# Attention over paged keys: keys kept as turned and read strided by the scores, probabilities turned before the scores, 0/1 masks, more work on VectorE

### What does this kernel compute?

```python
q, k, v = x @ Wq.T, x @ Wk.T, x @ Wv.T              # 8 query heads, 4 key heads of 32
q, k = rope(rms(q) * (1 + q_gain), pos), rope(rms(k) * (1 + k_gain), pos)   # pos = kv_len + t
k_blocks[blk, :, off], v_blocks[blk, :, off] = k, v  # blk by the table, 16 positions a block
scores = (q . k_all) * 256 ** -0.5
allowed = (kpos <= pos) & (kpos > pos - 128)
p = softmax(where(allowed, scores, -inf))
x = x + (p . v_all) @ Wo.T
x = x + weights[subject].T @ x + bias[subject]       # over the token axis
```

### Which lines change?

Six things are done together. (1) `kT` holds the turned keys as offset, block, batch, the order in which they stand in PSUM, and the scores read them with a stride. The value copies go through the same bank in the order of the destination. (2) TensorE turns the probabilities of pair n-2 before the scores of pair n, and VectorE copies them before the row minima. (3) The masks are 0 or 1, by comparison: GpSimd writes the last 48 columns, VectorE the first 128, two pairs ahead. The scores are small by a factor of 2**-80 and `row_min` multiplies by the query norm over it, spread to the rows by a product (`norm`). (4) `keep` is applied in the merge on VectorE; GpSimd's pass over the old rows is gone. (5) The swapped half of both rotations is on VectorE. (6) `rebuild` takes 64 rows at a time, the table loads are split over two queues, the mask limits come after the gathers, the first scratch store of the keys goes in two halves, and the shares of `copy_turned` differ.

```diff
-        kT = sb("kT", [P, B, NPOS])
+        kT = sb("kT", [P, BLOCK, NPOS // BLOCK, B])
-        "rpos": FAR * np.tile(np.arange(WRAP) % NPOS, (P, 1)),
+        "rpos": np.tile(np.arange(NPOS), (P, 1)),
...
-        dve_kinds = {"q": (0, 2), "k": (0, 2), "main": (0, 2, 4, 6)}
+        dve_kinds = {"q": (0, 1, 2, 3), "k": (0, 2), "main": (0, 2, 4, 6), "v": (1, 3), "norm": (0,)}
...
-            dst = kT[:, :, 64 * tile:64 * tile + nj * BLOCK] if kind == "k" else vTt[:, 0:B, 0:TAIL] if tile == 2 else vT[:, :, 64 * tile:64 * tile + 64]
-            return copy(dst.rearrange("p b (j o) -> p o j b", o=BLOCK)[:, 4 * q:4 * q + 4], src)
+            if kind == "v":
+                dst = vTt[:, 0:B, 0:TAIL] if tile == 2 else vT[:, :, 64 * tile:64 * tile + 64]
+                return copy(dst.rearrange("p b (j o) -> p b j o", o=BLOCK)[:, :, :, 4 * q:4 * q + 4], src.rearrange("p o j b -> p b j o"))
+            return copy(kT[:, 4 * q:4 * q + 4, 4 * tile:4 * tile + nj, :].rearrange("p o j b -> p o (j b)"), src.rearrange("p o j b -> p o (j b)"))
...
-                nc.gpsimd.tensor_tensor(old, old, keep[:, :].unsqueeze(2).broadcast_to([NENT, BLOCK, P]), ALU.mult).then_inc(kept, 1)
...
+            for n in range(NPAIR):
+                nc.gpsimd.tensor_scalar(mask[:, n, P:NPOS], C[:, COLS["rpos"][0] + P:COLS["rpos"][1]], upper[:, n:n + 1], None,
+                                        ALU.is_gt).then_inc(tail_mask_ready, 1)
...
-                dve.wait_ge(comp_done, k + 1)
-                rows = dst[0:NENT, 2, 512 * k:512 * k + 512]
-                v.tensor_tensor(rows, PB[0:NENT, 4 + k, :], rows, ALU.add).then_inc(merged, 1)
+                dve.wait_ge(comp_done, k // 2 + 1)
+                for o in range(4 * k, 4 * k + 4):
+                    rows = dst[0:NENT, 2, P * o:P * o + P]
+                    n = o // 2
+                    ins = v.scalar_tensor_tensor(rows, rows, keep[:, o:o + 1], PB[0:NENT, 4 + n // 4 + 2 * (o % 2), P * (n % 4):P * (n % 4) + P],
+                                                 ALU.mult, ALU.add)
+                ins.then_inc(merged, 1)
...
+                link(swapped(qsw[:, n, :].rearrange("p n (h d) -> p n h d", h=H), q4, ropeB[:, 0, n], [P, NTILE // 2, H, 16]))
+                link(straight(q4, q4, ropeA[:, 0, n], [P, NTILE // 2, H, HD]))
+                v.tensor_tensor(qs[:, n, :], qs[:, n, :], qsw[:, n, :], ALU.add).then_inc(q_roped, 1)
...
+            def main_mask(n):
+                for start in (0, NPOS):
+                    ins = v.tensor_scalar(mask[:, n, start:start + P], cst("rpos")[:, 0:P], lower[:, n:n + 1], None, ALU.is_lt)
+                ins.then_inc(main_mask_ready, 1)
...
-                    v.tensor_tensor_reduce(masked[:, n % 3, g, :], PB[:, g, 0:NPOS], mask[:, n, P * (g % 2):P * (g % 2) + NPOS], 1.0, 3e38,
+                    v.tensor_tensor_reduce(masked[:, n % 3, g, :], PB[:, g, 0:NPOS], mask[:, n, P * (g % 2):P * (g % 2) + NPOS],
+                                           rqS[:, n, g:g + 1], 3e38,
                                            ALU.add, ALU.min, low[:, n, g:g + 1]).then_inc(min_ready, 1)
...
             for n in range(NPAIR + 4):          # VectorE
+                if 2 <= n < NPAIR + 2:
+                    probs_main(n - 2)
+                if 1 <= n <= NPAIR:
+                    denominators(n - 1)
                 if n < NPAIR:
                     row_min(n)
+                if n + 2 < NPAIR:
+                    main_mask(n + 2)
...
-                a.activation(mabs[:, n % 2, :], cst("rpos"), ACT.Abs, bias=mid[:, n:n + 1]).then_inc(mabs_ready, 1)
-                act.wait_ge(mabs_ready, n + 1)
-                a.activation(mask[:, n, :], mabs[:, n % 2, :], ACT.Relu, bias=half_[:, n:n + 1]).then_inc(mask_ready, 1)
...
-                                           kT[rows, 2 * n + i, keys], start=True, stop=True, tile_position=(HD * g, 64 * i))
+                                           kT[rows, :, keys.start // BLOCK:keys.stop // BLOCK, 2 * n + i].rearrange("p o j -> p j o"), start=True, stop=True, tile_position=(HD * g, 64 * i))
...
             for n in range(NPAIR + 4):          # TensorE
+                if 2 <= n < NPAIR + 2:
+                    turn_probs(n - 2)
                 if n < NPAIR:
                     scores(n)
...
-                if 2 <= n < NPAIR + 2:
-                    turn_probs(n - 2)
                 if n >= 4:
                     (second_layer if n % 2 else project)(n // 2 - 2)
```

More of the change, by code:

```diff
@@ L50 @@
 NOPATCH = 100000.0
-FAR = 2.0 ** 100
+UNIT = 2.0 ** -80
 TWO_PI = 2.0 * np.pi
@@ L75, in shape_constants @@
         "second": o2[:, None],
-        "t127": (t + WINDOW - 1)[:, None],
-        "t129": (t + WINDOW + 1)[:, None],
+        "t1": (t + 1)[:, None],
+        "t128": (t + WINDOW)[:, None],
+        "tsel": (t[:, None] == np.arange(T)),
         "slot": np.stack([4 * k + quad - BACK for k in range(NROW)], 1),
@@ L251, in build @@
         block = ctx.enter_context(nc.Block())
-        turns = [(kind, 2, q) for kind in "vk" for q in range(4)] + [("tail", 0, q) for q in range(8)]
+        turns = [("v", 2, q) for q in range(4)] + [("k", 2, q) for q in range(4)]
+        turns += [("tail", 0, q) for q in range(8)]
         turns += [("v", tile, q) for tile in range(2) for q in range(4)]
-        turns += [("q", q // 2, q % 2) for q in range(4)]
+        turns += [("q", q % 2, q // 2) for q in range(4)]
         mains = [("main", 0, q) for q in range(8)]
         keys = [("k", tile, q) for tile in range(2) for q in range(4)]
-        turns += keys[:4] + mains[:4] + keys[4:]
+        turns += keys[:4] + mains[:4] + keys[4:7] + [("norm", 0, 0)] + keys[7:]
+        norms = turns.index(("norm", 0, 0))
         early = len(turns)
@@ L261, in build @@
         bank_of = [u % 8 for u in range(early)] + [4, 5, 6, 7]
-        dve_kinds = {"q": (0, 2), "k": (0, 2), "main": (0, 2, 4, 6)}
-        by_dve = [u >= 8 and (i + 2 * tile if kind == "q" else i % 4) in dve_kinds.get(kind, ()) for u, (kind, tile, i) in enumerate(turns)]
+        dve_kinds = {"q": (0, 1, 2, 3), "k": (0, 2), "main": (0, 2, 4, 6), "v": (1, 3), "norm": (0,)}
+        by_dve = [u >= 8 and (2 * i + tile if kind == "q" else i) in dve_kinds.get(kind, ()) for u, (kind, tile, i) in enumerate(turns)]
         def took(u):
@@ L276, in copy_turned @@
             bank = PB[:, bank_of[u], :]
+            if kind == "norm":
+                return copy(rqS[:, :, :].rearrange("p n g -> p (n g)"), bank[:, 0:NPAIR * G])
             if kind == "tail":
@@ L299, in _ @@
             sp.dma_start(C[:, 0:EARLY], const[:, 0:EARLY]).then_inc(got_early, 16)
+            for r in range(2, BT):
+                sp.dma_start(tab[T * r:T * r + T, :], table).then_inc(got_tab, 16)
             for i, n in enumerate((slice(0, NTILE // 2), slice(NTILE // 2, NTILE))):
@@ L313, in _ @@
             sp.dma_start(scratch_v, vg[0:NENT, 2, :]).then_inc(stored_v, 16)
-            sp.wait_ge(merged_k, 4)
-            sp.dma_start(scratch_k, kg[0:NENT, 2, :]).then_inc(stored_k, 16)
+            for h in range(2):
+                sp.wait_ge(merged_k, 2 * h + 2)
+                cols = slice(ROW // 2 * h, ROW // 2 * h + ROW // 2)
+                sp.dma_start(scratch_k[:, cols], kg[0:NENT, 2, cols]).then_inc(stored_k, 16)
             chunks = [(0, 2), (2, 4), (4, 6), (6, 7), (7, 8)]
@@ L381, in _ @@
                 nc.gpsimd.tensor_tensor(peq[:, tile, :], peq[:, tile, :], cst("entry"), ALU.mult).then_inc(peq_ready, 1)
[L382 to L394, removed]
+            pool.wait_ge(ct_int_ready, 1)
+            nc.gpsimd.tensor_copy(kvc[:, 1, :], cti[:, :])
+            link(nc.gpsimd.tensor_copy(kvc[:, 0, :], ints[:, 0, :]))
+            link(nc.gpsimd.tensor_tensor(kcd[:, :, :], kvc[:, :, 1::2], kvc[:, :, 0::2], ALU.subtract))
+            link(nc.gpsimd.tensor_scalar(kcd[:, :, :], kcd[:, :, :], cst("second"), None, ALU.mult))
+            link(nc.gpsimd.tensor_tensor(kcp[:, :, :], kcd[:, :, :], kvc[:, :, 0::2], ALU.add))
+            nc.gpsimd.tensor_scalar(upper[:, :], kcp[:, 1, :], cst("t128"), None, ALU.add)
+            link(nc.gpsimd.tensor_scalar(lower[:, :], kcp[:, 0, :], -1.0, float(WINDOW), ALU.mult, ALU.add))
+            link(nc.gpsimd.tensor_scalar(lower[:, :], lower[:, :], cst("t1"), None, ALU.max))
+            link(nc.gpsimd.tensor_tensor(lower[:, :], lower[:, :], kcp[:, 1, :], ALU.add))
+            for n in range(NPAIR):
+                nc.gpsimd.tensor_scalar(mask[:, n, P:NPOS], C[:, COLS["rpos"][0] + P:COLS["rpos"][1]], upper[:, n:n + 1], None,
+                                        ALU.is_gt).then_inc(tail_mask_ready, 1)
             def pick_weights():
@@ L418, in patch_gathered @@
                     bounds_check=NENT - 1, oob_is_err=False).then_inc(done[tile], 16)
[L421 to L438, removed]
             for tile in range(2):
-                patch_gathered(tile, kg, scratch_k, stored_k, got_kg, patched_k)
```

(138 more changed lines are left out.)

96 lines of the change are left out of this document (25 added, 71 removed).

### What does the profiler show before the change?

The page is one execution under the profiler, slowest core; times in us unless marked ns, Lnnn a source line. Parts: engine busy times, 40 slices in busy tenths (PEclk is TensorE's granted clock), DMA queues, the critical chain, the costliest instruction groups (busy, mean ns, idle before and its releaser), DMA issues.

```text
span 136.6 us, 3400 instructions
## 1 busy us (share of the span) xinstructions
PE 104.3 (76%) x1262; PEld 84.5 (62%) x1262; DVE 83.3 (61%) x281; ACT 97.2 (71%) x259; POOL 81.4 (60%) x102
## 2 busy tenths in 40 slices
PE   0079799996099469877958697979797979797962
PEld 0079688984099369644847374756565656565730
DVE  0478957909998957025759532656666666666431
ACT  0449367999999999999999737637676767676310
POOL 8247779999959988998300936614444444444400
PEclk9999999999658968999999655589999999999999
DMA  2976499996610721200000000000020002000211
GB/s 56 312 252 226 98 262 298 418 415 259 187 31 19 230 55 41 58 0 0 0 0 5 0 5 0 0 5 5 0 82 0 5 0 82 0 5 2 77 43 38
DMA packets 5632, 12.19 MB, mean 89 GB/s; under 512 B 1694, under 2 KB 4126, under 8 KB 4638
## 3 DMA queue, kind: packets, MB, share of 16 engines
q0 software_dynamic: 1376, 6.44, 14.1%
q1 hardware_dynamic: 3760, 4.87, 11.3%
q10 hardware_dynamic: 480, 0.66, 1.4%
HBM read 12.87 MB, written 2.62 MB: 113 GB/s over the span
## 4 chain that ended last, share of the span: by engine, by line
PE 37%; DVE 22%; POOL 15%; ACT 14%; issue 7%; DMA 3%; POOLq 0%; DVEq 0%
PE PB L954 7%; DVE kg L667 7%; DVE xboth L679 6%; PE PB L983 5%; ACT vT L291 5%; PE PB L989 5%; PE PB L886 4%; PE PB L934 3%; DMA ints<-in_kv_lens 3%; PE PB L999 3%; ACT kT L291 3%; POOL vg L374 3%; PE PB L968 3%; ACT v2t L281 3%; POOL kg L358 2%
## 5 line engine op out<-in xcount | busy, mean ns | idle before, releaser
L459 POOL TENSOR_TENSOR xboth<-xboth,rden 128x352 f32<-128x352 f32 x32 | 24.1, 773 | 35.1 <-DVE rden L672 35.1
L667 DVE CUSTOM_DVE_ANT_0 kg<-PB,mask 128x176 f32<-128x176 f32 x64 | 18.0, 337 | 19.9 <-PE PB L954 19.8
L796 ACT ACTIVATE xboth<-kg,low 128x176 f32<-128x176 f32 x64 | 27.4, 433 | 0.0
L804 ACT COPY xboth<-PB 128x256 f32<-128x256 f32 x16 | 6.0, 372 | 19.4 <-PE PB L964 19.4
L983 PEld LDWEIGHTS PB<-xboth,vg 128*32 128x32 f32 x256 | 4.7, 118 | 14.5 <-DVE xboth L679 13.9
L983 PE MATMUL PB<-xboth,vg 128*32 128x64 f32 x256 | 7.6, 242 | 7.9 <-DVE xboth L679 7.9
L886 PE MATMUL PB<-vTt,kT 128*96 128x128 f32 x64 | 9.7, 324 | 4.4 <-DVE vTt L606 4.4
L968 PE MATMUL PB<-C,xboth 128*128 128x128 f32 x64 | 13.0, 300 | 0.0
L954 PE MATMUL PB<-kT,qT 32*64 32x176 f32 (+2 forms) x384 | 11.1, 299 | 1.9 <-ACT kT L291 1.4
L679 DVE COPY xboth<-PB 128x512 f32<-128x512 f32 x16 | 10.7, 670 | 3.1 <-PE PB L968 3.1
L886 PEld LDWEIGHTS PB<-vTt,kT 128*96 128x96 f32 x64 | 9.3, 204 | 5.0 <-DVE vTt L606 4.8
(11 more groups left out here) (181 smaller groups left out, 268.9 us busy)
## 6 DMA issues: line engine op xcount, KB each, us to landing
xn<-in_x SPq DMA_DIRECT2D x2, 512.0 KB, 6.1
scratch_v<-vg SPq DMA_DIRECT2D x1, 768.0 KB, 4.3
scratch_k<-kg SPq DMA_DIRECT2D x1, 768.0 KB, 4.3
out<-xn SPq DMA_DIRECT2D x3, 256.0 KB, 2.5
wT<-in_w_qkvT SPq DMA_DIRECT2D x1, 512.0 KB, 9.6
C<-in_shape_const ACTq DMA_DIRECT2D x1, 504.0 KB, 8.9
woT<-in_w_oT SPq DMA_DIRECT2D x1, 256.0 KB, 9.6
out<-xn SPq DMA_DIRECT2D x2, 128.0 KB, 2.0
```

Of the source, the lines that this page charges most:

```text
L459: nc.gpsimd.tensor_tensor(pr, pr, rden[:, n, 2 * j:2 * j + 2].unsqueeze(2).broadcast_to([P, 2, NPOS]), ALU.mult).then_inc(normed, 1)
L667: v.tensor_tensor_reduce(masked[:, n % 3, g, :], PB[:, g, 0:NPOS], mask[:, n, P * (g % 2):P * (g % 2) + NPOS], 1.0, 3e38, ALU.add, ALU.min ...
L796: a.activation(prob[:, n % 3, g // 2, SECOND * (g % 2):SECOND * (g % 2) + NPOS], masked[:, n % 3, g, :], ACT.Exp, scale=-1.0, bias=low[:, ...
```

### What were the times without the change?

| what | value |
|---|---|
| time, median of 3 runs | 137.37 us (137.18 to 137.71) |
| profiled execution: its time | 138.45 us |
| profiled execution: its span | 136.6 us |
| mean granted TensorE clock | 0.913 of full |
| TensorE matmul busy | 104.3 us (76%) |
| ScalarE busy | 97.2 us (71%) |
| VectorE busy | 83.3 us (61%) |
| GpSimd busy | 81.4 us (60%) |

### What happened to the run time?

New time over old: 0.920, so faster.

The changed kernel takes 127.03 us (median of 10 runs, 125.86 to 128.13) where the kernel before takes 137.79 us beside it. The ratio is 0.920, with a 95% interval of 0.916 to 0.924: 10.8 us less. The forecast was 128.0 us, in a range of 122.5 to 134.5.

A forecast was written before the change was run, and what follows sets the result against it. The prediction took ScalarE to bound the kernel before the first scores (VectorE after the change) and TensorE to become the loop's bound: 137.4 - 8.3 - 2.4 = 126.7, with 1.3 us held back 128.0 us, range 122.5 to 134.5.

The forecast's parts named there:

- The first scores at 62.5 us: Ahead of the attention loop: first scores start near 62.5 instead of 70.85 us, 8.3 us gained, with VectorE the new bound.
- VectorE's new queue: Ahead of the first scores: merged values at 35 us, merged keys 40, queries and norms 50, then about 12 us of copies.
- ScalarE as the bound, with the masks first: Gather to first scores, kernel before: ScalarE makes 32 mask passes of some 0.55 us, then copies from 45.98 to 70.85 us.
- The loop, 0.2 us in each of 12 turns at full clock: Attention loop: 3.1 to 3.15 us a turn instead of 3.33, TensorE the bound, 2.4 us gained over about 12 turns.
- way to slower: Scores reading keys with stride 352: if 0.64 us became two and a half times as long, 15 us added, about 142 us.
- The turns at the low clock gain nothing: Attention loop: only turns at full clock gain; those at the low clock gain nothing.
- The 1.3 us held back for further waits: Turning stage: 1.3 us held back for waits between VectorE, TensorE and ScalarE that the count leaves out.
- The copy off the chain: Attention loop: with probabilities turned ahead of the scores, their 0.59 us copy runs beside the scores and TensorE becomes the bound.

### Why the forecast time was right though several of its steps were not

**The main cause.** The changed kernel is 10.8 us faster (127.03 for 137.79 us), for two reasons. Ahead of the attention loop the copies of turned keys and values no longer write scattered elements, which gives about three quarters of the 8.2 us gained there. In the loop the copy of the probabilities no longer stands in a row with scores, row minima and weighing. Both were shown by single edits. Writing the turned banks in the order of their destination, one edit alone in the kernel before, brought the first scores from 70.85 to 64.79 us and the time from 137.69 to 131.16 us. The new order of the loop, alone in the kernel before, brought the time to 132.52 us. Taking the new order out of the changed kernel cost all that the change gains: 137.72 us. The first scores then still came 8.7 us sooner than in the kernel before, but the way from there to the scores of pair 15 took 58.9 instead of 52.0 us.

**The first scores at 62.5 us: they came at 62.65 us.** The prediction read VectorE's new queue as merged values at 35 us, merged keys at 40, queries rotated and norms summed at 50, and 12 us of copies. The trace shows 35.9, 40.8 and 50.6 us, and 11.6 us from there to the end of VectorE's last copy. It worked because the lengths of nearly all the moved operations already stood in the rows of the kernel before: 1.2 us for 1024 elements of a product or a sum, 0.69 us for a contiguous bank copied by VectorE.

**ScalarE as the bound, with the masks first: half right.** The prediction had ScalarE as the bound from the gather to the first scores, first with its 32 mask passes, then with its copies. From the first turned block at 45.98 us on it was, but the 17.3 us of mask passes were not what cost most of the time. With the masks left out of the kernel before, ScalarE sat idle for 8.7 us, since the merges on VectorE and the turning on TensorE were not ready, and took the first turned block at 44.00 us; the first scores came 1.8 us sooner. The median time fell by 1.8 us, and the one run at a higher clock (0.958 for 0.936) by 4.1 us. The chain of waits of the kernel before (start, us, what) has no mask pass in it. Up to the first turned block it runs through GpSimd's pass over the old rows, a sum on VectorE, and TensorE's product that puts the new keys in place:

```profile
26.86 3.61 POOL vg L374
...
33.53 3.26 DVE qsw L605
...
37.30 5.98 PE PB L886 x32
43.27 2.66 PE PB L921 x32
```

The copies in the order of the destination alone gave 6.5 us. Mask-sized passes laid back on ScalarE in the changed kernel cost 4.1 us in one run and put the first scores 3.7 us later; 3.0 us of that VectorE had lost already at the key norm, whose root came 3.75 us later. So the masks may matter more once the copies are short. What was left open: how much of the remaining 2 us ahead of the first scores belongs to the masks, how much to the earlier gathers (their first issue came at 9.57 instead of 13.80 us), how much to the merges and rotations on VectorE, and how much to the product for the keys, which took 5.98 us before, mostly at the lower clock, and twice 1.12 us after, at full clock. The gathers, the merges with the rotations, and the product were not tried alone.

**The loop, 0.2 us in each of 12 turns at full clock: this step failed.** It took TensorE to become the bound at 3.1 to 3.15 us a turn, with its work as it was. But reading the keys with a stride of 352 elements made the 24 score matmuls of a pair take 0.94 us instead of 0.60. The prediction had this as its way to slower, priced at two and a half times, and left it out of the likely sum; it is about one and a half times, and there in every pair. TensorE is indeed the bound, 32.0 of 32 us busy, but at 3.28 us a pair and not at 3.1. Against 3.33 us before, the nine full-clock intervals between pair 6 and pair 15 gave 0.45 us instead of 1.8. With the keys contiguous and all else as changed a pair took 3.08 us and the kernel 125.1 us; its chain of waits then passes through GpSimd's normalization too, so the 3.08 us are not TensorE's work alone. At the lower clock the stride cost next to nothing: 1.01 and 1.02 us for the strided scores of two pairs, 0.96 us for contiguous ones in the kernel before.

On this the Trainium skill, Advanced Engine Details and Errata, section Memory Cachelines, says that SBUF works in lines of 16 bytes and that accesses which each fall on another line pay a penalty. The traces agree on both sides: TensorE's strided reads took 0.94 for 0.60 us, and ScalarE's value copies, which wrote with a stride of 512 bytes, 1080 for 625 ns. The runs of 4 elements that the new copies write are 16 bytes.

**"The turns at the low clock gain nothing": this missed as well, the other way.** Between the first scores and those of pair 6 the changed kernel needs 20.1 us where the kernel before needed 22.1. In these two traces TensorE was granted the lower of its two levels (half of full) from about 76 to 89.6 us before, through most of three turns of 5.5, 4.4 and 5.3 us, and from about 62 to 68.3 us after, mostly through transposes. Ahead of the fall after, TensorE had been busy 0.76 us in the 3 us from 58 us on; ahead of the fall before it had worked with gaps: 0.58 us of the one from 74 us, 0.76 of the next. The changed kernel with contiguous keys was as idle there (0.88 us busy in the 3 us from 58 us on, 0.33 in the next), yet kept the full clock through these turns, which took 19.1 us.

The order of the loop alone accounts for more than this gain. In the kernel before it shortened the six intervals from 22.1 to 18.7 us, and taken out of the changed kernel it lengthened them from 20.1 to 23.4 us: 3.4 and 3.3 us. The rest of the change costs 1.3 to 1.4 us there in either order. The clock is not separated from the order in these numbers, since the lower clock falls on other turns in each of the four traces, and the granted clock differs between runs of one kernel, too (0.931 to 0.970 in the kernel with contiguous keys). So 2.0 us of the loop's gain lie in the early turns, and the gain goes with the order in both pairs of kernels; what part the clock has in its size stays open.

That the time lies within 1 us of the forecast is luck in part. For the loop 2.4 us were forecast at full clock and none in the early turns; 0.45 us (over nine intervals) and 2.0 us came, and the two misses nearly cancel. The 1.3 us held back for further waits were not needed.

**The copy off the chain: right, and worth more than forecast.** The prediction had the copy of the turned probabilities run beside the scores, with TensorE as the bound. It does. But the change itself made the old chain longer: scores 0.94 for 0.60 us, and each of the four row minima 0.32 for 0.26 us from start to start. (The only new thing in that operation is the norm for each row by which it multiplies; it was not tried alone.) In the old order these add up, to 3.95 us a pair instead of 3.33. In the new order they run beside each other. So the order hides costs that the other parts bring, and 0.05 us a pair is what remains of it.

### What carries over to other kernels?

Before work is moved off the busiest engine, look at what it would wait for next: 17.3 us of masks brought the first scores 1.8 us sooner, and a copy pattern of one line 6.1. Where ScalarE or VectorE turns a layout round on the way out of PSUM, write the contiguous runs and let the read of PSUM have the stride. When a layout moves a stride from a copy done once to an operand read in every pass, take the price of that read into the likely sum, by a run if no row shows it; and when one part of a change lengthens a chain that another part takes apart, test each part alone, since their sum says little.

### What did the runs show of the hardware that I had not expected?

**A strided read of PSUM cost next to nothing here.** The new value copies read their bank with a stride of 128 elements and write runs of 4. On ScalarE a bank of 512 took 600 ns, a contiguous one 580 ns (the projected queries), and on VectorE 670 ns against 672 ns for the key copy with its contiguous runs. What was slow before was the scattered write to SBUF.

**One VectorE operation of 0.42 us took 3.25 us while GpSimd worked.** The timeline of the kernel before (start, us, engine, line, operation, what) has the first of four equal sums, of which the others take 0.42 us; it ends within 0.3 us of GpSimd's pass over the old rows.

```profile
32.90 3.60 POOL L374 TENSOR_TENSOR kg<-kg,keep 96x2048 f32<-96x2048 f32 x1
...
33.53 3.25 DVE L605 TENSOR_TENSOR qsw<-qsw 128x256 f32<-128x256 f32 x1
```

The chain of waits ran through it, so GpSimd's pass held up VectorE by 2.8 us there. The change takes the pass away, and the same sum over all 1024 elements takes 1.21 us. The Trainium skill, SBUF — State Buffer, section Who interferes with whom, says that a VectorE instruction with two SBUF inputs and a GpSimd instruction that reads SBUF share a port pair, and that the one which comes second waits for the whole of the first. This row agrees. In the loop of the changed kernel two mask passes of VectorE take 0.47 us beside an idle GpSimd and 1.12 us when GpSimd is at work, on the normalization and then on the second layer's weights. The same section counts such passes (one tensor and a scalar for each row) among those that can take the shared pair, and the rows fit that too:

```profile
65.15 0.47 DVE L638 TENSOR_SCALAR mask<-C,lower 128x128 f32<-128x128 f32 x2
...
71.13 1.50 POOL L433 TENSOR_TENSOR xboth<-xboth,rden 128x352 f32<-128x352 f32 x2 [1.04 <-DVE rden L659]
...
72.28 1.12 DVE L638 TENSOR_SCALAR mask<-C,lower 128x128 f32<-128x128 f32 x2
72.60 0.72 POOL L424 TENSOR_TENSOR wbd<-wsel,C 128x256 f32<-128x256 f32 x1
```
